# Two tiles' scores searched between down blocks, in a fourth bank that then holds the gathered sum

## The chip, the cores and the metric

The kernel runs on all 8 cores of one Trainium2 chip. Each core works on its own 512 tokens and nothing is exchanged between cores. The metric is the device time of the slowest core in microseconds (us), for one launch of the program. Engines are named as in the profile: PE is TensorE (its weight loads are PEld), DVE is VectorE, ACT is ScalarE, POOL is GpSimd, SP is SyncE, which here only issues transfers.

## The reference: what is computed

An expert layer, a small linear branch, and the same expert layer again, each on the layer-normed residual stream:

```
x = x + 0.5 * ffn(layernorm(x))
x = x + attn(layernorm(x))        # u @ W_b_rank @ W_b_state, six 2x2 butterfly levels, @ W_c_rank @ W_c_model, + D_vec * u
x = x + 0.5 * ffn(layernorm(x))

def ffn(x):                       # x: 512 tokens a core, D = 512; H = 4 heads, K = 8, DK = 64, E = 4096 experts
    q1, q2 = split(x @ Wq)        # two half queries of 64 for each head
    sim1, sim2 = q1 . keys1, q2 . keys2            # 128 scores a side, for each head
    s1, i1 = top_k(sim1, 8); s2, i2 = top_k(sim2, 8)
    scores = s1[:, None] + s2[None, :]             # 64 candidates
    final_scores, pick = top_k(scores, 8); final_indices = i1 * 128 + i2 at the picks
    hidden = silu(x . e_down[final_indices]) * relu(final_scores)
    return sum over heads and picks of hidden * e_up[final_indices]
```

## The kernel before, in words

A core's 512 tokens are four tiles of 128. There are two stages, one for each expert layer, with the branch between them.

**Two ways to the experts.** For tiles 1 to 3 the layer is computed densely: `silu(x @ e_down.T)` for all 4096 experts, in 32 *down blocks* of 128 experts, is multiplied by a *gate* (the relu'd score where the expert was picked, else zero), and 32 *up blocks* multiply the result with `e_up`. For tile 0 the 33 *picks* (32 picked rows and one shared row) are gathered from DRAM by POOL: DVE multiplies a row with x and sums it (`project`, line 820), ACT takes silu and weights it (`pick_hidden`, 550 and 553), and DVE adds the weighted up row to a running sum (`add`, 829 and 836). The sum is in `acc` in SBUF for the first picks, and from pick `DOWN_PICKS` on in `acc_p`, bank 3 of the PSUM tensor `B`.

**High and low parts.** Every product of two fp32 operands is done as three matmuls (`three`, 988), of high and low parts. ACT makes the high part of a weight block (`weights_high`, 505), POOL or DVE the low part (`weights_low`, 385 and 866); for hidden blocks it is `hidden_high` (582) on ACT and `hidden_low` on POOL (392) or, every sixth, on DVE (849). A weight block's slot comes round every `NW` = 6 blocks.

**PSUM.** There are eight banks. `O` (four) holds in turn the scores, the gates (two batches of two banks) and the outputs. `B` (four) holds queries and transposes, then the down blocks in rotation (`B[:, i % 4]`), then in the up phase x of tile 0 (`xs_p`, bank 2) and the sum (`acc_p`, bank 3).

**The search.** For each tile and each pair of heads (`HALVES`, eight of them) PE makes the scores of one bank, and DVE takes the best 8 of four rows of 128 (`best`: 697 values, 706 places). A tile's ten `merge` steps then combine both sides. Before the down phase all eight halves are searched, with the merge of tile 1 between them.

**Gates.** Twelve batches, four for each of tiles 1 to 3. DVE makes one-hots of a batch (`one_hots`: 796, 802, 807), with merge steps of the following tiles between; ACT spreads one of them (`place_values`, 543), PE multiplies them (`gates`, 1036), ACT copies the part for down blocks to come (`gates_copy`, 533), and DVE multiplies the part for blocks already done (`gates_mult`, 858). Blocks after a tile's last batch are gated by POOL (443) or DVE (843). `GATES_AT` says before which down block each batch stands; other constants follow from it. `CUT` is the block from which a tile's gates come ahead of the silu. `AHEAD_AT` is the down block from which hidden blocks are prepared for the up phase, `AHEAD` how many blocks that leaves. `DOWN_PICKS` is how many picks are projected in the down phase.

**Order.** Every engine has one order of instructions, written out by hand in these loops, and waits on semaphores. Nothing is scheduled by a tool.

## Time and profile before

| | before |
|---|---|
| median of 3 runs (lowest to highest) | 446.17 us (444.61 to 446.82) |
| the profiled execution | 448.88 us, of which the slowest core (core 2) spans 447.3 us |
| spans of the eight cores | 437.5 to 447.3 us, granted clock 0.969 to 0.980 |
| busy share of core 2's span | PE 87%, PEld 77%, DVE 79%, ACT 51%, POOL 55% |
| down phase from the first gates to the last, stage 0 and 1 | 63.0 to 139.1 us and 290.0 to 355.8 us |
| up blocks, stage 0 and 1 | 149.8 to 229.8 us and 366.1 to 444.1 us |

The trace is of the slowest core. A row in order of time gives the start, how long the group of merged instructions took, engine, line, operation, output<-input, count, and in brackets the idle time before it with what ended it. PE's ends are modelled. The 1.6 us between span and time lie outside the first and last instruction.

### The profile page before, as it was taken

To read this page: it belongs to the slowest core of one execution; us is meant where nothing else is said; L and a number is where in the kernel's file an instruction comes from. 1 tells how busy PE (TensorE), PEld (TensorE's weight loads), DVE (VectorE), ACT (ScalarE), POOL (GpSimd) and SP (SyncE) were. 2 spreads that over 40 slices of the span, in tenths; PEclk is the share of its full clock that TensorE was granted. 3 is DMA by queue.
4 is the path that set the end of the run, shared out by engine and by line. 5 is a ranking of instruction groups with operands and counts; after the bars stand their busy time and mean duration, and the time that the engine had idled before them with its cause. 6 is when DMAs were issued, how large, how long until landed. Compare 5 with 4: busy or idle time off the path is not lost.

```text
span 447.3 us, 8563 instructions; the slowest of 8 cores (437.5 to 447.3 us)
## 1 busy us (share of the span) xinstructions
PE 389.0 (87%) x2173; PEld 345.1 (77%) x2173; DVE 355.3 (79%) x840; ACT 228.4 (51%) x573; POOL 245.7 (55%) x244
## 2 busy tenths in 40 slices
PE   5798739879898979899869999799999996989887
PEld 5798639879888857667757889799999994767765
DVE  2699946998476989999874589848756598899995
ACT  2333327557646555656622313567776655565561
POOL 3827996486855679889521100001415155989872
PEclk9899959989998999999989999989999999999999
DMA  7407554576444435455360122715544432434542
GB/s 187 135 1 202 177 151 132 134 221 215 126 155 124 130 117 153 147 166 189 132 228 8 48 96 73 249 58 188 194 153 144 151 114 96 128 123 138 171 148 95
DMA packets 30065, 62.59 MB, mean 140 GB/s; under 512 B 9707, under 2 KB 10347, under 8 KB 30016
## 3 DMA queue, kind: packets, MB, share of 16 engines
q1 hardware_dynamic: 20512, 54.05, 37.8%
q0 software_dynamic: 9504, 7.98, 6.7%
q8 instruction: 19, 0.31, 0.3%
q14 instruction: 30, 0.25, 0.2%
HBM read 79.21 MB, written 9.44 MB: 198 GB/s over the span
## 4 chain that ended last, share of the span: by engine, by line
PE 39%; DVE 17%; issue 15%; DMA 12%; ACT 8%; POOL 7%; DVEq 0%; ACTq 0%; SPq 0%; POOLq 0%
PE B L988 22%; PE O L1036 8%; DMA rows<-experts,idx 6%; PE O L988 5%; DMA raw<-weights 4%; DVE w L866 4%; DVE rows L820 3%; DVE B L836 3%; ACT w L505 3%; POOL hs L392 3%; ACT hot L543 3%; DMA hid<-query_weights 2%; POOL w L385 2%; DVE gated L802 1%; PE O L1100 1%
## 5 line engine op out<-in xcount | busy, mean ns | idle before, releaser
L988 PE MATMUL O<-w,hs 128*128 128x512 f32 x576 | 138.8, 395 | 16.7 <-POOL hs L392 9.3
L988 PEld LDWEIGHTS O<-w,hs 128*128 128x128 f32 x576 | 105.6, 188 | 48.6 <-issue 27.4
L988 PE MATMUL B<-xT,w 128*128 128x384 f32 x768 | 141.2, 340 | 0.0
L988 PEld LDWEIGHTS B<-xT,w 128*128 128x128 f32 x768 | 133.9, 190 | 0.1
L406 POOL DMA_INDIRECT rows<-experts,idx x64 | 79.3, 1239 | 60.2 <-DVE share L766 37.2
L505 ACT CAST w<-raw 128x512 fp32r<-128x512 f32 x128 | 78.3, 616 | 26.2 <-DMA raw<-weights 17.9
L385 POOL TENSOR_TENSOR w<-raw,w 128x512 fp32r<-128x512 f32 x36 | 49.2, 1378 | 49.8 <-ACT w L505 49.4
L1036 PE MATMUL O<-hot 128*128 128x128 f32 x384 | 53.8, 300 | 22.9 <-ACT hot L543 19.1
L1036 PEld LDWEIGHTS O<-hot 128*128 128x128 f32 x384 | 51.0, 212 | 26.8 <-issue 26.8
L392 POOL TENSOR_TENSOR hs<-hid,hs 128x384 fp32r<-128x384 f32 x56 | 59.7, 1069 | 14.2 <-ACT hs L582 13.0
L866 DVE TENSOR_TENSOR w<-raw,w 128x512 fp32r<-128x512 f32 x60 | 60.6, 1011 | 2.5 <-ACT w L505 2.5
L543 ACT COPY hot<-gated 32x256 f32<-32x256 f32 x96 | 38.7, 403 | 17.1 <-DVE gated L802 16.2
L858 DVE TENSOR_TENSOR hid<-hid,O 128x288 f32<-128x288 f32 (+2 forms) x24 | 16.3, 680 | 36.9 <-ACT hid L563 29.1
L550 ACT ACTIVATE hval<-hval 128x1 f32<-128x1 f32 x66 | 13.4, 203 | 57.4 <-DVE rows L820 55.2
L443 POOL TENSOR_TENSOR hid<-hid,tmp 128x128 f32<-128x128 f32 (+1 forms) x28 | 20.6, 757 | 36.9 <-ACT hid L533 33.6
L820 DVE SCALAR_TENSOR_TENSOR rows<-rows,B 128x512 f32<-128x512 f32 x50 | 33.8, 677 | 3.3 <-DMA rows<-experts,idx 3.3
L836 DVE SCALAR_TENSOR_TENSOR B<-rows,hval,B 128x512 f32<-128x512 f32 x48 | 35.7, 743 | 0.0
L582 ACT CAST hs<-hid 128x384 fp32r<-128x384 f32 x64 | 32.0, 503 | 0.2 <-issue 0.2
L807 DVE TENSOR_TENSOR hot<-iota,pick 128x1024 f32<-128x1024 f32 x24 | 31.1, 1295 | 0.0
L836 DVE SCALAR_TENSOR_TENSOR acc<-rows,hval,acc 128x512 f32<-128x512 f32 x14 | 21.2, 1511 | 12.4 <-ACT hval L553 12.4
L988 PE MATMUL B<-xT,wq 128*128 128x256 f32 x192 | 25.5, 293 | 6.2 <-DVE xT L681 6.2
L988 PEld LDWEIGHTS B<-xT,wq 128*128 128x128 f32 x192 | 24.6, 201 | 7.4 <-issue 7.4
(99 smaller groups left out, 407.4 us busy)
## 6 DMA issues: line engine op xcount, KB each, us to landing
raw<-weights SPq DMA_DIRECT2D x64, 512.0 KB
lows<-w SPq DMA_DIRECT2D x16, 512.0 KB, 5.2
w<-lows SPq DMA_DIRECT2D x16, 512.0 KB, 5.3
xres<-x SPq DMA_DIRECT2D x4, 256.0 KB, 5.6
hid<-query_weights SPq DMA_DIRECT2D x2, 512.0 KB, 7.8
rows<-last_expert POOLq DMA_DIRECT2D x2, 512.0 KB
rows<-experts,idx POOLq DMA_INDIRECT x64
y<-xres SPq DMA_DIRECT2D x4, 256.0 KB, 2.1
```

The costliest lines, as they stand in the source:

```text
L385: pool.tensor_tensor(slot[:, L, :], raw[:, n // 2 % NR, n % 2, :], slot[:, H, :].bitcast(F32), ALU.subtract).then_inc(split_pool, 1)
L392: pool.tensor_tensor(slot[:, L, :], hid[:, u, :], slot[:, H, :].bitcast(F32), ALU.subtract).then_inc(hid_low_pool, 1)
L406: pool.indirect_dma_start(slot, None, experts_d, bass.IndirectOffsetOnAxis(ap=idx[:, k - 1:k], axis=0), bounds_check=last_expert, oob_is_e ...
L505: act.copy(w[:, n % NW, H, :], raw[:, p % NR, n % 2, :]).then_inc(w_high, 1)
L543: ins = act.copy(hot1[rows_of, n % 2, q, :, :], gated1[rows_of, n % 2, :, :])
L582: act.copy(hs[:, u % NH, H, :], hid[:, u, :]).then_inc(hid_high, 1)
L807: dve.tensor_tensor(hot2[:, n % 2, :, :], iota2[:].unsqueeze(1).to_broadcast([P, GB, P]), picks[:, 1, :].unsqueeze(2).to_broadcast([P, GB, ...
L820: dve.scalar_tensor_tensor(out=down_row, in0=down_row, scalar=1.0, in1=xs_row, op0=ALU.mult, op1=ALU.mult, accum_out=hval[:, 0, k:k + 1]). ...
L836: dve.scalar_tensor_tensor(out=sum_out, in0=up_row, scalar=hval[:, 2, k:k + 1], in1=sum_in, op0=ALU.mult, op1=ALU.add).then_inc(added, 1)
L866: dve.tensor_tensor(slot[:, L, :], raw[:, n // 2 % NR, n % 2, :], slot[:, H, :].bitcast(F32), ALU.subtract).then_inc(split_dve, 1)
L988: ins = pe.matmul(out, lhs(a), rhs(b), start=first and k == 0, stop=last and k == 2)
L1036: ins = pe.matmul(out[:, g, :], hot2[:, n % 2, g, :], hot1[:, n % 2, :, g, :], start=True, stop=True)
```

## The change

- `GATES_AT` becomes `[8, 11, 14, 16, 19, 20, 22, 23, 25, 26, 28, 29]`; it was `[8, 9, 11, 13, 15, 16, 18, 20, 22, 23, 25, 27]`. So `CUT` goes from 9, 16, 23 to 9, 20, 26, `AHEAD_AT` from 28 to 30, `AHEAD` from 4 to 2, `DOWN_PICKS` from 8 to 6, and the first gather from down block 11 to 14. DVE gates 6 blocks a stage, not 9, and POOL 17, not 14.
- Only the four halves of tiles 1 and 0 are searched ahead of the down phase. Those of tiles 2 and 3 (in the new order (2,0), (2,1), (3,0), (3,1)) are computed by PE before down block 7 and before gate batches 1, 2 and 3, all into bank 3 of `B`, each after the search before it; DVE searches them after the one-hots of batch 0 and, for the others, after the gates are multiplied in batches 1, 2 and 3.
- Down blocks rotate over three banks of `B`, and the sum of the gathered rows is in bank 3 of `B` from the first pick on; `acc` is gone.
- Where only one tile's columns wait for gates, `tmp` is used as 15 slots of 128 columns. On POOL the gating of a step stands ahead of its weight remainder.

```diff
-GATES_AT = [8 + n * 7 // 4 for n in range(BATCHES)]
+GATES_AT = [8, 11, 14, 16, 19, 20, 22, 23, 25, 26, 28, 29]
+DOWN_BANKS = 3
...
+        tmp1 = tmp[:].rearrange("p j n -> p (j n)").rearrange("p (j n) -> p j n", n=P)
...
-        HALVES = [(1, 0), (0, 0), (1, 1), (0, 1), (2, 0), (3, 0), (2, 1), (3, 1)]
+        HALVES = [(1, 0), (0, 0), (1, 1), (0, 1), (2, 0), (2, 1), (3, 0), (3, 1)]
+        FIRST_HALVES = 4
...
+        LATE_AT = GATES_AT[0] - 1
...
+        def sims_of(t, h2):
+
+            out = O[:, bank(t, h2), :] if HALVES.index((t, h2)) < FIRST_HALVES else B[:, DOWN_BANKS, :]
+            return out
+
+        def values_of(i):
+
+            if gated_first(i) == 1:
+                return tmp1[:, i % (NTMP * ND), :]
+            return tmp[:, i % NTMP, 0:gated_first(i) * P]
...
             for s in range(STAGES):
                 for i in range(STEPS):
+                    gates_of(s, i)
                     if i + NW not in DVE_ITEMS and (s == 0 or i + NW >= STEPS):
                         weights_low(s * ITEMS + i + NW)
-                    gates_of(s, i)
                     gathers(s, i)
...
-                    first = act.activation(hid[:, i, a * P:], B[:, i % 4, a * P:DT], ACT.Silu)
+                    first = act.activation(hid[:, i, a * P:], B[:, i % DOWN_BANKS, a * P:DT], ACT.Silu)
...
-                    dve.tensor_scalar(acc[:], up_row, hval[:, 2, k:k + 1], None, ALU.mult).then_inc(added, 1)
+                    dve.tensor_scalar(acc_p, up_row, hval[:, 2, k:k + 1], None, ALU.mult).then_inc(added, 1)
                 else:
                     dve.wait_ge(added, n)
-                    if k == DOWN_PICKS:
-                        dve.wait_ge(silu_done, (s + 1) * STEPS)
-                    sum_in = acc[:] if k <= DOWN_PICKS else acc_p
-                    sum_out = acc[:] if k < DOWN_PICKS else acc_p
-                    dve.scalar_tensor_tensor(out=sum_out, in0=up_row, scalar=hval[:, 2, k:k + 1], in1=sum_in,
+                    dve.scalar_tensor_tensor(out=acc_p, in0=up_row, scalar=hval[:, 2, k:k + 1], in1=acc_p,
...
                 for n in range(BATCHES):
                     one_hots(s, *divmod(n, NB))
+                    if n == 0:
+                        best(s, *HALVES[FIRST_HALVES])
                     if n:
                         gates_mult(s, *divmod(n - 1, NB))
+                    if 0 < n < len(HALVES) - FIRST_HALVES:
+                        best(s, *HALVES[FIRST_HALVES + n])
...
-                if i >= 4:
-                    pe.wait_ge(silu_done, s * STEPS + i - 3)
+                if i >= DOWN_BANKS:
+                    pe.wait_ge(silu_done, s * STEPS + i - DOWN_BANKS + 1)
...
                 for i in range(STEPS):
+                    if i == LATE_AT:
+                        scores(s, *HALVES[FIRST_HALVES])
                     for t, b in batches_before(i):
+                        if t == 0 and b:
+                            scores(s, *HALVES[FIRST_HALVES + b])
                         gates(s, t, b)
                     down(s, i)
```

PE, stage 0, from the last queries (`B<-xT,wq`) on: `O<-keys,hs` or `B<-keys,hs` are scores, `B<-xT,w` down blocks (12 matmuls each), `O<-hot` a batch of gates. Before:

```order
L988 MATMUL B<-xT,wq 128x256 x48
L988 MATMUL O<-keys,hs 128x256 x24
L988 MATMUL B<-xT,w 128x384 x96
L1036 MATMUL O<-hot 128x128 x8
L988 MATMUL B<-xT,w 128x384 x12
```

The same place after:

```order
L1007 MATMUL B<-xT,wq 128x256 x48
L1007 MATMUL B<-xT,w 128x384 x84
L1007 MATMUL B<-keys,hs 128x256 x6
L1007 MATMUL B<-xT,w 128x384 x12
L1057 MATMUL O<-hot 128x128 x8
L1007 MATMUL B<-xT,w 128x384 x36
L1007 MATMUL B<-keys,hs 128x256 x6
```

Four halves of scores have gone from between the queries and the down blocks; one stands after seven down blocks, and the next after three more behind the first gates.

DVE, stage 0, batch 3 of the gates: `hid<-hid,O` is `gates_mult`, `MAX` and `MAX_INDEX` a search, the rest one-hots (`eq`, `gated`, `hot`) with merge steps (`s`, `i`) between. Before:

```order
L858 TENSOR_TENSOR hid<-hid,O 128x9x4x8
L796 TENSOR_TENSOR eq<-iota,pick 128x256
L753 TENSOR_TENSOR s<-s,i 128x256 x2
L802 TENSOR_TENSOR gated<-eq,pick 128x256
L756 TENSOR_REDUCE i<-s 128x64
L807 TENSOR_TENSOR hot<-iota,pick 128x1024
```

The same place after:

```order
L873 TENSOR_TENSOR hid<-hid,O 128x9x4x8
L716 MAX v<-B 128x8 x4
L725 MAX_INDEX i<-v,B 128x8 x4
L815 TENSOR_TENSOR eq<-iota,pick 128x256
L772 TENSOR_TENSOR s<-s,i 128x256 x2
L821 TENSOR_TENSOR gated<-eq,pick 128x256
L775 TENSOR_REDUCE i<-s 128x64
L826 TENSOR_TENSOR hot<-iota,pick 128x1024
```

A search of bank 3 of `B` now stands between the multiplied gates of one batch and the one-hots of the next.

DVE, stage 0, after the last batch: `hid<-hid,tmp` gates a block, `w<-raw,w` is `weights_low`, the two `SCALAR_TENSOR_TENSOR` are `add` and `project`. Before:

```order
L858 TENSOR_TENSOR hid<-hid,O 128x23x4x8
L843 TENSOR_TENSOR hid<-hid,tmp 128x384 x5
L866 TENSOR_TENSOR w<-raw,w 128x512
L836 SCALAR_TENSOR_TENSOR acc<-rows,hval,acc 128x512
L820 SCALAR_TENSOR_TENSOR rows,hval<-rows,xs 128x512
L843 TENSOR_TENSOR hid<-hid,tmp 128x384
```

The same place after:

```order
L873 TENSOR_TENSOR hid<-hid,O 128x26x4x8
L858 TENSOR_TENSOR hid<-hid,tmp 128x384 x4
L881 TENSOR_TENSOR w<-raw,w 128x512
L851 SCALAR_TENSOR_TENSOR B<-rows,hval,B 128x512
L839 SCALAR_TENSOR_TENSOR rows,hval<-rows,xs 128x512
L858 TENSOR_TENSOR hid<-hid,tmp 128x384
```

The sum is in bank 3 of `B`, one gating less stands here, and this round of four instructions comes twice, not four times, before the up phase.

## Rows read from the trace of the kernel before

**Rows 1.** The page, part 5: groups: count | busy us, mean ns | idle before
```profile
L820 DVE SCALAR_TENSOR_TENSOR rows<-rows,B 128x512 f32<-128x512 f32 x50 | 33.8, 677 | 3.3 <-DMA rows<-experts,idx 3.3
...
L836 DVE SCALAR_TENSOR_TENSOR B<-rows,hval,B 128x512 f32<-128x512 f32 x48 | 35.7, 743 | 0.0
...
L836 DVE SCALAR_TENSOR_TENSOR acc<-rows,hval,acc 128x512 f32<-128x512 f32 x14 | 21.2, 1511 | 12.4 <-ACT hval L553 12.4
```

**Rows 2.** Waits of the whole run: us in total, times, longest us
```profile
PE O L1036 <- ACT hot L543: 19.1, 8, 10.2
...
PE O L988 <- POOL hs L392: 9.3, 13, 2.1
```

**Rows 3.** PE in order of time, stage 0, first and last gates
```profile
63.03 3.75 PE L1036 MATMUL O<-hot 128*128 128x128 f32 x16 [10.23 <-ACT hot L543]
...
66.44 3.17 PE L988 MATMUL B<-xT,w 128*128 128x384 f32 x12
...
135.92 3.22 PE L1036 MATMUL O<-hot 128*128 128x128 f32 x16 [2.10 <-DVE hid L858]
```

**Rows 4.** PE in order of time, stage 1 down phase
```profile
270.26 16.81 PE L988 MATMUL B<-xT,w 128*128 128x384 f32 x96
...
289.96 3.61 PE L1036 MATMUL O<-hot 128*128 128x128 f32 x16 [2.88 <-ACT hot L543]
...
302.40 1.95 PE L1036 MATMUL O<-hot 128*128 128x128 f32 x16
...
308.34 1.95 PE L1036 MATMUL O<-hot 128*128 128x128 f32 x16
...
353.78 2.02 PE L1036 MATMUL O<-hot 128*128 128x128 f32 x16 [0.60 <-DVE hid L858]
```

**Rows 5.** PE in order of time, stage 1 up phase
```profile
366.05 4.28 PE L988 MATMUL O<-w,hs 128*128 128x512 f32 x18
...
431.62 12.50 PE L988 MATMUL O<-w,hs 128*128 128x512 f32 x54 [1.25 <-DVE hs L849]
```

**Rows 6.** ACT in order of time, before first gates of stage 0; block 28, stage 1
```profile
60.64 0.61 ACT L505 CAST w<-raw 128x512 fp32r<-128x512 f32 x1
...
61.15 1.64 ACT L543 COPY hot<-gated 32x256 f32<-32x256 f32 x4
...
360.12 0.49 ACT L561 ACTIVATE tmp<-B 128x384 f32<-128x384 f32 x1 [1.08 <-PE B L988]
...
361.73 0.29 ACT L553 ACTIVATE hval<-hval,share 128x1 f32<-128x1 f32 x1
```

**Rows 7.** DVE in order of time, queries and searches of stage 1
```profile
258.00 0.88 DVE L697 MAX8 v<-O 128x8 f32<-128x128 f32 x4
...
260.07 0.87 DVE L697 MAX8 v<-O 128x8 f32<-128x128 f32 x4
...
266.44 0.69 DVE L688 TENSOR_TENSOR hs<-B,hs 128x512 fp32r<-128x512 f32 x1 [1.56 <-ACT hs L519]
```

**Rows 8.** DVE in order of time, stage 1, end of down phase and up phase
```profile
369.84 1.94 DVE L836 SCALAR_TENSOR_TENSOR acc<-rows,hval,acc 128x512 f32<-128x512 f32 x1
...
377.08 0.75 DVE L836 SCALAR_TENSOR_TENSOR acc<-rows,hval,acc 128x512 f32<-128x512 f32 x1 [1.14 <-ACT hval L553]
...
378.22 0.68 DVE L820 SCALAR_TENSOR_TENSOR rows<-rows,B 128x512 f32<-128x512 f32 x1
...
390.37 0.68 DVE L820 SCALAR_TENSOR_TENSOR rows<-rows,B 128x512 f32<-128x512 f32 x1
...
392.85 0.67 DVE L820 SCALAR_TENSOR_TENSOR rows<-rows,B 128x512 f32<-128x512 f32 x1
```

**Rows 9.** POOL in order of time, two instructions of the up loop
```profile
389.39 1.28 POOL L406 DMA_INDIRECT rows<-experts,idx  x1 [0.16 <-issue]
...
390.70 1.02 POOL L392 TENSOR_TENSOR hs<-hid,hs 128x384 fp32r<-128x384 f32 x1
```

**Rows 10.** DVE in order of time, last sum of stage 0
```profile
223.42 0.74 DVE L836 SCALAR_TENSOR_TENSOR B<-rows,hval,B 128x512 f32<-128x512 f32 x1
```

More of the change, by code:

```diff
@@ L558, in silu @@
                 if a:
-                    if i - NTMP >= CUT[0]:
-                        act.wait_ge(*gated(s, i - NTMP))
-                    first = act.activation(tmp[:, i % NTMP, 0:a * P], B[:, i % 4, 0:a * P], ACT.Silu)
+                    if a == 1:
+                        before = i - NTMP * ND
+                    else:
+                        before = max(i - NTMP, CUT[1] - 1)
+                    if before >= CUT[0]:
+                        act.wait_ge(*gated(s, before))
+                    first = act.activation(values_of(i), B[:, i % DOWN_BANKS, 0:a * P], ACT.Silu)
                 if a < ND:
-                    first = act.activation(hid[:, i, a * P:], B[:, i % 4, a * P:DT], ACT.Silu)
+                    first = act.activation(hid[:, i, a * P:], B[:, i % DOWN_BANKS, a * P:DT], ACT.Silu)
                 first.then_inc(silu_done, 1)
@@ L693, in best_values @@
                 dve.wait_ge(sim_done, half_no(s, t, h2) + 1)
-                sims = O[:, bank(t, h2), :].rearrange("p (h s k) -> p h s k", h=2, s=2)
+                sims = sims_of(t, h2).rearrange("p (h s k) -> p h s k", h=2, s=2)
                 for h in range(2):
@@ L702, in best_places @@
                 dve.wait_ge(best_c, half_no(s, t, h2) * 2 + 1)
-                sims = O[:, bank(t, h2), :].rearrange("p (h s k) -> p h s k", h=2, s=2)
+                sims = sims_of(t, h2).rearrange("p (h s k) -> p h s k", h=2, s=2)
                 for h in range(2):
@@ L716, in best_and_merge @@
                 k = 0
-                for t, h2 in HALVES[first:]:
+                for t, h2 in HALVES[first:FIRST_HALVES]:
                     for step in (best_values, best_places):
@@ L1013, in scores @@
                 j = HALVES.index((t, h2))
-                if j >= 4:
-                    pe.wait_ge(best_c, (half_no(s, *HALVES[j - 4]) + 1) * 2)
+                if j > FIRST_HALVES:
+                    pe.wait_ge(best_c, (half_no(s, *HALVES[j - 1]) + 1) * 2)
+                elif j == FIRST_HALVES:
+                    pe.wait_ge(q_low, (s + 1) * QUERIES)
                 elif s == 0:
@@ L1020, in scores @@
                 for h in range(2):
-                    ins = three(O[:, bank(t, h2), h * PAIR:h * PAIR + PAIR], lambda a: qT[:, a, 2 * h2 + h, t * P:t * P + P],
+                    ins = three(sims_of(t, h2)[:, h * PAIR:h * PAIR + PAIR], lambda a: qT[:, a, 2 * h2 + h, t * P:t * P + P],
                                 lambda b: keys[:, b, 2 * h2 + h, :], True, True)
@@ L1032, in gates @@
                 else:
-                    pe.wait_ge(best_c, (s + 1) * 2 * NT * 2)
+                    pe.wait_ge(best_c, (s * len(HALVES) + FIRST_HALVES) * 2)
                 out = O[:, 2 * (n % 2):2 * (n % 2) + 2, :].rearrange("p a x -> p (a x)").rearrange("p (g y) -> p g y", g=GB)
@@ L1049, in down @@
                 for c in range(KC):
-                    ins = three(B[:, i % 4, 0:DT], lambda a: w[:, n % NW, a, c * P:c * P + P],
+                    ins = three(B[:, i % DOWN_BANKS, 0:DT], lambda a: w[:, n % NW, a, c * P:c * P + P],
                                 lambda b: xT[:, b, c, P:], c == 0, c == KC - 1)
@@ L1113, in branch_out @@
                 pe.matmul(B[:, t, :], zT[:, t, :], M[:], start=False, stop=True).then_inc(y_done, 1)
-            def pair_scores(s, pair):
-                for t, h2 in HALVES[4 * pair:4 * pair + 4]:
-                    scores(s, t, h2)
             pe.wait_ge(consts, 1)
@@ L1128, in _ @@
             x_transposed(0, 3)
-            pair_scores(0, 0)
+            for t, h2 in HALVES[:FIRST_HALVES]:
+                scores(0, t, h2)
             queries(0, 1, 0)
             queries(0, 1, 1)
-            pair_scores(0, 1)
             for s in range(STAGES):
                 for i in range(STEPS):
+                    if i == LATE_AT:
+                        scores(s, *HALVES[FIRST_HALVES])
                     for t, b in batches_before(i):
+                        if t == 0 and b:
+                            scores(s, *HALVES[FIRST_HALVES + b])
                         gates(s, t, b)
```

6 lines of the change are left out of this document (2 added, 4 removed).

## The prediction

> **What bounds the kernel now.** I read the waits of the whole run first. PE, busy 87% of the span, waits for ACT's copies of one-hots ahead of its gate matmuls, 19.1 us, and for POOL's low parts of hidden blocks in the up phase, 9.3 us [rows 2]. So PE sets the end, and what holds it differs by phase. Then I read PE in order of time. Down phase, first to last gates: stage 0 takes 63.03 to 139.14, 76.1 us [rows 3]; stage 1 takes 289.96 to 355.80, 65.8 us [rows 4]. Eight down blocks take 16.81 us, so one is 2.10; a batch of gates and two down blocks repeat after 308.34 - 302.40 = 5.94, so a batch is 1.74 [rows 4]. Twelve batches and the 19 down blocks between them are 20.9 + 39.9 = 60.8; the slow restart adds about 2.6 (the first gates 3.75 and 3.61 where later ones take 1.95; the first down block some 0.8) [rows 3, 4]. Against this 63.4, stage 0 loses 12.7 us and stage 1 only 2.4. The same code differs because in stage 0 POOL also makes the low parts of the down weights and DVE's instructions are held meanwhile.
>
> In the up phase a block is 12.50 / 6 = 2.08 us [rows 5], 66.7 for 32; stage 1 takes 444.2 - 366.05 = 78.1 [rows 5] and loses 11.4. Between the last gates (355.80) and the end lie 88.4 us; stage 0 is alike. The loop that holds PE is DVE's: project, low weight part, add come round in 392.85 - 390.37 = 2.48 us [rows 8], POOL's gather and low part in about the same [rows 9]; both are full, PE's 2.08 is not.
>
> **Start of the down phase.** Stage 0: the first gates wait for ACT, whose copy of the one-hots starts at 61.15, right behind the high part of weight block 13 (60.64 + 0.61) [rows 6], and that block waits for its load. None of this chain is touched, so the first gates stay at 63.0. The four searches that leave DVE's queue before it gain nothing here: ACT is what comes last. Stage 1: PE may start down block 0 when the last query's low part is there, 266.44 + 0.69 = 267.1 [rows 7], not at 270.26 [rows 4]. Eight blocks 16.8, one half of scores (0.8: 6 matmuls of 256 columns, about half of a down block's 12 of 384), and the unchanged 2.9 us of ACT [rows 4] give first gates at 287.6, so 2.4 us earlier. But three halves of scores now come after the first gates in each stage, 2.4 us of PE.
>
> **Gate phase.** PE's work from the first to the last gates is now 20.9 + 21 x 2.10 + 2.4 + 2.6 = 70.0. Two of the five down blocks that followed the last gates now precede them: before stands at 139.1 + 4.2 = 143.3 and 355.8 + 4.2 = 360.0 for the same work. A search is 260.07 - 258.00 = 2.07 us [rows 7]; three of them now stand in DVE's order, each after PE's scores, with one-hots of the next batch queued behind it, and ACT and then PE's next gates wait for these. I walked it through, batch by batch, with the durations of the trace. Batches 1 to 3 have three and two down blocks ahead (8.9 and 6.8 us of PE with batch and scores); DVE needs about 4.2 us in stage 1 and 6 in stage 0 for one-hots and merges, and 2.1 for the search, so it fits. Then come four gaps of a single down block (batches 5, 7, 9, 11): there ACT's gates copy and one-hot copies (1.64 [rows 6] and about 0.6) are longer than PE's 2.10 by 0.3, and at batch 11 DVE must also wait for a weighted pick behind ACT's silu: 1.9 to 2.2. In stage 0, with merges stretched to 5 us a batch, batches 4 to 7 lose about 3.7 more. Idle: 7.0 in stage 0 (bounds 3.5, as in stage 1, and 12.7 + 3 x 2.07 = 18.9, all kept and all searches on the path); 3.5 in stage 1 (2.4 to 8.6). Last gates end at 63.0 + 70.0 + 7.0 = 140.0, gain 3.3; and at 287.6 + 70.0 + 3.5 = 361.1, loss 1.1.
>
> **Three banks.** A down block now waits for the silu of three blocks before. In stage 1 a silu starts about 0.2 us after its block and takes 0.49 [rows 6], against 4.2 us of two blocks in other banks: nothing. Before the first gates of stage 0 silus are late behind weight loads, but PE then has 10.23 us of idle [rows 3] to hide it. Cost nought; without that cover, one or two us. The Trainium skill (Perfetto Trace Analysis, Identifying Performance Opportunities) says that the same gap repeating on an engine that should be full can mean too few PSUM buffers; by that this rotation would show such gaps. The rows above give it no room, which is why it is only a rival below.
>
> **The sum in PSUM.** The 14 adds in SBUF average 1.51 us, 48 in PSUM 0.743 [rows 1]. One in SBUF takes 0.75 where POOL is quiet and 1.94 beside a POOL low part [rows 8], so it is the beside, not the size. 14 x 0.77 = 10.8 us of DVE time go, but most of it where ACT's weights or picks are waited for next. The Trainium skill (VectorE: DVE Perf Modes, The TRN2 errata) gives a PSUM source 62 cycles more than an SBUF one; by it the moved adds would each be slower by 0.06 us when undisturbed, some 0.9 us in all. The undisturbed rows, 0.75 and 0.743, do not show that.
>
> **Up phase.** Count from the last gates' end, T, in stage 1; before, the walk ends at 88.4, less the two moved blocks 84.2. ACT's round for a down block (silu, weights, hidden block, pick) takes 1.9 us, 360.12 to 362.02 [rows 6]. Block 30 ends at T + 4.2, so hidden block 0 is cast at 5.8, its low part is there at 6.9, and up block 0 starts at 6.9, not at 6.3. Block 1 starts at 9.4; the cast of block 2 stands behind pick 5, which waits for DVE's project 5 at 10.0: up block 2 starts at 12.8, 1.3 us late. DVE enters its up loop at 11.7 with pick 6; before, it entered at 378.22 - 355.80 = 22.4 with pick 8 [rows 8], or 18.2 less the moved blocks, and in the walk pick 8 also stands near 18. So DVE does not finish the picks sooner. What changes is which hidden block goes with which pick: the low parts on DVE were of blocks 8, 14, 20, 26 and are of 6, 12, 18, 24, 30, each made with four blocks' lead while the pick is now two lower. DVE reaches block 24 at 62.9 and block 30 at 76.8 (2.40 us an iteration, which is 2.48 with every sixth shorter), with 1.6 us for the first rows to land late (3.3 us in all before [rows 1]). PE waits there about 1.5, 1.6 and 1.2 us and ends two blocks later, at 76.9 + 4.2 = 81.1. Before, block 26 was the last wait (1.25 us) and six blocks, 12.50 us, came after [rows 5]. Gain 3.1 in stage 1; bounds: lost 0.8 (two more gathers and picks in the loop, 0.4 each) and won 8 (all but 3 us of the idle gone). Stage 0 is alike, but the branch starts with DVE's last sum, whose end goes from 224.16 - 143.3 = 80.8 [rows 10] to 79 after T: gain about 2.2.
>
> **Sum.** -3.3 - 2.2 + 1.1 - 3.1 = -7.5 us. The profiled execution took 448.88 us, 2.7 more than the median of the runs, and would be 441.4; from the median, 446.17 - 7.5 = 438.7.
>
> **Rivals.**
> 1. *The searches hold the gates* (the other side). With scores, search, one-hots, copy and gates in a ring, each of the three searches could land on PE's path in each stage, on top of the idle of before: 18.9 and 8.6 us of idle, not 7.0 and 3.5, so +17.0: 455.7. For it: in stage 0 DVE is what PE's gates wait for through ACT already. Against: batches 1 to 3 have the longest gaps. It decides from 9.7 us more idle than forecast on, over both gate phases. Chance 0.09.
> 2. *The up phase gains nothing*: two more picks in a full loop cancel the better end, while the gate phases do as forecast, -3.3 + 1.1: 444.0; with a little of the idle of three banks, 445. Chance 0.15.
> 3. *The up phase loses nearly all its idle*: the loop's lead is enough from the start, so PE waits 3 us, not 8, in both stages: 438.7 - 2 x 3.5 = 431.7. For it: the early waits of before stand beside adds of 1.94 us that go. Against: DVE's loop is still full. Chance 0.14.
> 4. *Three banks are too few*, silus behind the one-hot copies: a repeating 0.3 us at 20 blocks of each stage, 12 us, 450.7. Against: the rows above. Chance 0.03.
>
> **How the numbers follow.** The forecast has 0.59. What a measurement of this kernel can tell from no change is about 0.5%, 2.2 us. Range: 431.5 to 446, which takes in rivals 2 and 3 and leaves out 1, 4 and the ends. Faster than 443.9: the forecast but for a twentieth of it, rival 3, and a third of rival 2, 0.75; slower (448.4 or more): rivals 1 and 4, 0.12; same: the rest, 0.13.
>
> **What would show it.** Stage 0's first gates still near 63 us with PE idle about 10 before; stage 1's 2.4 us earlier. No add near 1.5 us. From last gates to the end 81 us in stage 1, PE's last wait ahead of up block 30. Idle before gates at the single gaps, most at batch 11. I am wrong if the gates of batches 2 to 5 wait over 2 us each (rival 1), or if up blocks still wait 11 us (rival 2).

## The result and the profile after

The changed kernel takes **459.88 us** (median of 4 runs, 456.54 to 466.48), the kernel before beside it 446.15 (4 runs, 444.61 to 446.82): ratio **1.03, 95% interval 1.02 to 1.04**. The forecast was 438.7, faster. It is 14 us slower, and missed by 21. (Ratios here and below leave out runs in which one die was clearly slower than the other, so they need not be those of the medians.)

First the list of cores of the changed kernel: span and mean granted TensorE clock.

```profile
core 0: 449.8 us, clock 0.911
...
core 5: 461.1 us, clock 0.843
core 6: 449.8 us, clock 0.962
core 7: 445.6 us, clock 0.966
```

Before, all eight cores had 0.969 to 0.980 and spans of 437.5 to 447.3. Now only cores 6 and 7 look like that; 0 to 3 have 0.901 to 0.911, 4 and 5 have 0.843 and 0.845. The row of the granted clock on the page's 40 slices, of core 5, says when:

```profile
PEclk9999878888888788888899998788888778888887
```

Now PE in order of time behind the first gates of stage 0, on core 5 and then on core 7. They do the same work at the same moment, as before did [rows 3]: start, duration, idle before.

```profile
59.56 3.75 PE L1057 MATMUL O<-hot 128*128 128x128 f32 x16 [9.22 <-ACT hot L558]
62.96 6.79 PE L1007 MATMUL B<-xT,w 128*128 128x384 f32 x36
69.59 0.97 PE L1007 MATMUL B<-keys,hs 128*128 128x256 f32 x6
70.39 2.31 PE L1057 MATMUL O<-hot 128*128 128x128 f32 x16
72.43 7.36 PE L1007 MATMUL B<-xT,w 128*128 128x384 f32 x36
```

```profile
60.24 3.60 PE L1057 MATMUL O<-hot 128*128 128x128 f32 x16 [9.60 <-ACT hot L558]
63.59 6.51 PE L1007 MATMUL B<-xT,w 128*128 128x384 f32 x36
69.94 0.87 PE L1007 MATMUL B<-keys,hs 128*128 128x256 f32 x6
70.65 1.95 PE L1057 MATMUL O<-hot 128*128 128x128 f32 x16
72.35 6.49 PE L1007 MATMUL B<-xT,w 128*128 128x384 f32 x36
```

Up to 62.9 they agree. Then core 5 turns slow in every row: three down blocks take 7.36 us and not 6.49, a batch of gates 2.31 and not 1.95. The table of stretches gives the granted clock (third figure from the end), core 5 first, then core 7:

```profile
66.00:70.00 4.00, 4.00 (x26) 4.00 (x25) 0.45 (x1) 2.19 (x6) 3.85 (x8) 0.97 0.60 206
70.00:72.00 2.00, 2.00 (x18) 2.00 (x17) 1.23 (x7) 0.91 (x3) 1.59 (x2) 0.81 0.54 150
150.00:225.00 75.00, 72.87 (x268) 58.38 (x269) 71.22 (x123) 43.74 (x124) 60.14 (x53) 0.80 0.49 151
```

```profile
66.00:70.00 4.00, 4.00 (x25) 4.00 (x24) 0.45 (x1) 2.55 (x6) 3.85 (x8) 1.00 0.54 175
70.00:72.00 2.00, 2.00 (x20) 2.00 (x19) 0.98 (x6) 1.06 (x3) 1.46 (x2) 1.00 0.57 189
150.00:225.00 75.00, 68.08 (x283) 52.19 (x282) 70.33 (x125) 44.43 (x124) 57.56 (x50) 0.98 0.51 159
```

The granted clock of core 5 falls to 0.81 of full speed at about 70 us. So does that of cores 0 to 4, all between 69.2 and 71.1 us, each counted from its core's own start, and core 1 although it had come back from half clock (0.50, the 1.2 GHz level) only 3 us before. On core 5 it stays there until 232 us, 163 us in all, but for 3.4 us at 0.50. Cores 4 and 5 fall again at 298 us, behind the first gates of stage 1, to the end. The profile before has no such stretch; the same windows of its core 2:

```profile
70.00:72.00 2.00, 2.00 (x19) 2.00 (x18) 1.63 (x4) 1.13 (x3) 1.85 (x5) 1.00 0.63 115
150.00:225.00 75.00, 67.25 (x280) 50.69 (x280) 71.10 (x121) 43.52 (x121) 59.14 (x52) 1.00 0.48 146
```

The rest is the schedule, and answers to the rows shown of before. The adds [rows 1] on the page:

```profile
L851 DVE SCALAR_TENSOR_TENSOR B<-rows,hval,B 128x512 f32<-128x512 f32 x64 | 47.7, 745 | 10.7 <-ACT hval L568 10.7
```

All 64 take 745 ns on average; none is near 1.5 us (the longest on any core takes 0.76). The waits of core 7 [rows 2]:

```profile
PE O L1057 <- ACT hot L558: 20.0, 8, 9.6
...
PE O L1007 <- POOL hs L407: 8.9, 9, 2.5
```

These hardly moved. PE's last wait of stage 1 [rows 5], on core 7, stands ahead of up block 30, as forecast:

```profile
436.61 4.54 PE L1007 MATMUL O<-w,hs 128*128 128x512 f32 x18 [1.25 <-DVE hs L864]
```

### The profile page after: what moved, and what is told of

The parts are those of the page before. It is cut to its first block, busy times and chain, and to the rows that moved or that the text cites. A ratio compares the mean times of both kernels' runs of the same rounds, so it can differ in the third digit from the quotient of the medians.

```text
span 461.1 us, 8561 instructions; the slowest of 8 cores (445.6 to 461.1 us)
## 1 busy us (share of the span) xinstructions
PE 421.6 (91%) x2173; PEld 382.1 (83%) x2173; DVE 343.4 (74%) x832; ACT 229.6 (50%) x579; POOL 253.4 (55%) x252
## 4 chain that ended last, share of the span: by engine, by line
PE 74%; DVE 9%; issue 7%; ACT 5%; DMA 2%; POOL 2%; ACTq 0%; SPq 0%; DVEq 0%; POOLq 0%
PE O L1007 32%; PE B L1007 29%; PE O L1057 9%; ACT hot L558 2%; DMA hid<-query_weights 2%; DVE rows L839 1%; ACT w L520 1%; DVE lay L790 1%; PE O L1121 1%; PE B L1129 1%; DVE xT L700 1%; PE B L1134 1%; DVE eq L815 1%; POOL w L400 1%; POOL hs L407 1%
## 5 line engine op out<-in xcount | busy, mean ns | idle before, releaser
L1007 PE MATMUL O<-w,hs 128*128 128x512 f32 x576 | 154.8, 437 | 6.4 <-POOL hs L407 6.4
L1007 PE MATMUL B<-xT,w 128*128 128x384 f32 x768 | 155.2, 363 | 4.5 <-DVE hs L707 3.2
L1007 PEld LDWEIGHTS O<-w,hs 128*128 128x128 f32 x576 | 125.6, 219 | 34.7 <-issue 9.2
L1007 PEld LDWEIGHTS B<-xT,w 128*128 128x128 f32 x768 | 146.1, 211 | 5.7 <-issue 5.7
L1057 PE MATMUL O<-hot 128*128 128x128 f32 x384 | 59.7, 322 | 17.1 <-ACT hot L558 17.1
L1057 PEld LDWEIGHTS O<-hot 128*128 128x128 f32 x384 | 56.8, 234 | 20.1 <-issue 20.0
L851 DVE SCALAR_TENSOR_TENSOR B<-rows,hval,B 128x512 f32<-128x512 f32 x64 | 47.7, 745 | 10.7 <-ACT hval L568 10.7
L458 POOL TENSOR_TENSOR hid<-hid,tmp 128x128 f32<-128x128 f32 (+1 forms) x34 | 28.8, 867 | 47.9 <-ACT hid L548 42.7
L558 ACT COPY hot<-gated 32x256 f32<-32x256 f32 x96 | 38.7, 403 | 14.4 <-DVE gated L821 13.5
L580 ACT ACTIVATE tmp<-B 128x128 f32<-128x128 f32 (+2 forms) x46 | 16.6, 361 | 29.7 <-PE B L1007 27.5
L548 ACT COPY hid<-O 128x736 f32<-128x736 f32 (+2 forms) x24 | 12.6, 525 | 33.9 <-PE O L1057 33.9
```

The source lines that it names most:

```text
L558: ins = act.copy(hot1[rows_of, n % 2, q, :, :], gated1[rows_of, n % 2, :, :])
L851: dve.scalar_tensor_tensor(out=acc_p, in0=up_row, scalar=hval[:, 2, k:k + 1], in1=acc_p, op0=ALU.mult, op1=ALU.add).then_inc(added, 1)
L1007: ins = pe.matmul(out, lhs(a), rhs(b), start=first and k == 0, stop=last and k == 2)
L1057: ins = pe.matmul(out[:, g, :], hot2[:, n % 2, g, :], hot1[:, n % 2, :, g, :], start=True, stop=True)
```

## The experiments

For each kernel I read PE in order of time and took four durations: from the first to the last gates ("gates") and from there to the last up block ("up"), in both stages. The table has means over the cores that kept their clock (all eight unless said), and times as medians.

```
                                 us      gates 0  up 0   gates 1  up 1
before                           446.15   75.1    90.0    65.5    88.4
forecast for the change          438.7    77.0    83.6    73.5    81.1
after, cores 6 and 7             459.88   79.2    88.8    75.6    83.8
after, core 5 (fallen)                    82.8    90.0    82.9    87.8
e1  bank and sum only            441.8    73.6    88.4    66.0    87.0
e3  all but the places           441.07   73.6    88.7    67.9    86.7
e6  late end, no three in a row  444.08   77.7    88.4    70.7    84.3
e9  after, idle filled           450.34   78.4    88.9    72.7    83.8
e10 e3, idle filled              439.94   72.5    88.5    66.7    86.7
```

Where the last gates are at down step 29 and not 27 (forecast, after, e6, e9), "gates" holds 4.2 us more of down blocks and "up" 4.2 less. Each run has its clocks; a pair of cores (0 and 1, 2 and 3, ...) is called fallen where its mean was under 0.95. How often a pair falls differs between the chips: the kernel before had 4 of 44 and 5 of 72 pairs fallen on the chip of e1 to e8, 12 of 116 on that of e9 to e12, and 15 of 44 on that of e13 and e14.

### The change taken apart: e1, e2, e3, and the change again: e4

e1 is before with the three-bank rotation and the sum in the fourth bank from its first pick:

```
-                    first = act.activation(hid[:, i, a * P:], B[:, i % 4, a * P:DT], ACT.Silu)
+                    first = act.activation(hid[:, i, a * P:], B[:, i % DOWN_BANKS, a * P:DT], ACT.Silu)
-                    sum_in = acc[:] if k <= DOWN_PICKS else acc_p
-                    sum_out = acc[:] if k < DOWN_PICKS else acc_p
-                    dve.scalar_tensor_tensor(out=sum_out, in0=up_row, ..., in1=sum_in,
+                    dve.scalar_tensor_tensor(out=acc_p, in0=up_row, ..., in1=acc_p,
```

> The kernel before, with down blocks in three banks of B and the sum of the gathered rows in the fourth from the first pick on; order and places as before. Theory A (three down blocks in a row behind the first gates let the granted clock fall to 0.81): the clock stays near 0.97 on all cores, as before. Theory B (any relief of the waits in the end of the down phase, by the cheaper adds, lets it fall): some cores fall under 0.92. Both: adds at 0.75 us instead of 1.51 take 1 to 2 us off the start of each up phase, so 442 to 445 us where the clock holds; if the adds are hidden, 446.

Measured: 441.8 us (6 runs, 441.0 to 443.04), ratio 0.991 (0.987 to 0.994), no pair fallen. Bank and sum alone win 1.5 to 1.7 us in three of the four phases and lose 0.5 in the fourth.

e2 is before with the new places, and the two edits that these need (silu slots, POOL's order):

```
-GATES_AT = [8 + n * 7 // 4 for n in range(BATCHES)]
+GATES_AT = [8, 11, 14, 16, 19, 20, 22, 23, 25, 26, 28, 29]
```

> The kernel before with only the new places of the gate batches (and the 15 slots for silu values that they need); all searches ahead of the down phase, four banks, the sum in SBUF. Theory A: the clock falls to 0.81 from about 70 us on, on most cores, in most runs, mean clock 0.84 to 0.91, time 455 to 465 us. Theory B: the clock stays at 0.97 and the time is within 4 us of before; at the full clock the late places cost some 3 us at the single gaps and at the start of the up phase.

Measured: 464.85 us (7 runs, 460.01 to 471.21), ratio 1.036 (1.028 to 1.045). 20 of 28 pairs fallen, some in every run. The places alone do it.

e3 is the changed kernel with that one line undone, so that searches, fourth bank and sum stay:

```
-GATES_AT = [8, 11, 14, 16, 19, 20, 22, 23, 25, 26, 28, 29]
+GATES_AT = [8 + n * 7 // 4 for n in range(BATCHES)]
```

> The changed kernel with the places of the gate batches as before: searches moved, three banks, sum in the fourth bank. Theory A: the clock stays near 0.97. With one and two down blocks between the first batches, the search, one-hots and copies do not fit, so PE waits some 1.5 to 3 us at batches 1 to 3 in each stage: 446 to 454 us. Theory B: the clock falls here too, on some cores to 0.90, and the time is 455 or more.

Measured: 441.07 us (6 runs, 438.6 to 449.46), ratio 0.988 (0.983 to 0.992), two pairs fallen in one run. PE's idle in the gate phases is 4.6 to 6.8 us in stage 0 and 1.7 in stage 1, so the three searches fit even between the old places; my 1.5 to 3 us of waits there were wrong. Stage 1 starts its gates 2.2 us earlier and spends 1.9 us more on the scores that moved behind them: moving the search wins nothing beyond e1.

e4 is the changed kernel, unaltered, beside e1 to e3.

> The changed kernel once more, on the same chip as the three others and in the same hour. If the fallen clock belongs to this kernel, its mean clock is under 0.92 on at least one pair of cores in most runs, and the time 455 to 467; if it was a matter of that chip or hour, the clock is 0.97 on all cores and the time 445 to 450.

Measured: 465.69 us (8 runs, 457.76 to 474.41), ratio 1.026 (1.020 to 1.033), 23 of 32 pairs fallen, in every run, though not always the same pairs. The kernel before, beside these four: 447.28 (11 runs), 4 of 44 pairs fallen. Their mean clocks, 0.90, are those of the fallen pairs here, so it seems to have the same fall, seldom; no trace of it shows one.

### What in the places brings the fall: e5 to e8

Four lists of places in the changed kernel:

```
after: GATES_AT = [8, 11, 14, 16, 19, 20, 22, 23, 25, 26, 28, 29]
e5:    GATES_AT = [8, 11, 12, 14, 15, 16, 18, 20, 22, 23, 25, 27]
e6:    GATES_AT = [8, 9, 11, 13, 15, 17, 19, 21, 23, 25, 27, 29]
e7:    GATES_AT = [8, 9, 12, 15, 16, 18, 19, 21, 23, 25, 27, 29]
e8:    GATES_AT = [8, 10, 12, 14, 15, 16, 18, 20, 22, 23, 25, 27]
```

> The changed kernel with its gates at down steps 8, 11, 12, 14, 15, 16, 18, 20, 22, 23, 25, 27: one stretch of three down blocks, right behind the first gates; from the sixth batch on as before the change. Theory A (three down blocks in a row behind the first gates, after the slow restart, are what makes the granted clock fall to 0.81): this one stretch is enough; several pairs of cores show a mean granted clock of 0.84 to 0.91 and the time is 450 to 465 us. Theory C (it is how little the gates interrupt PE over the whole gate phase): the clock stays at 0.97 and the time is that of the search alone, 440 to 442 us.

Measured: 457.44 us (6 runs, 455.67 to 465.86), ratio 1.025 (1.017 to 1.032), 20 of 24 pairs fallen. One stretch of three, right behind the first gates, is enough. In the profiled run all eight cores fell in stage 0; core 0, PE in order of time:

```profile
62.01 3.75 PE L1057 MATMUL O<-hot 128*128 128x128 f32 x16 [8.70 <-ACT hot L558]
65.41 6.99 PE L1007 MATMUL B<-xT,w 128*128 128x384 f32 x36
72.23 0.97 PE L1007 MATMUL B<-keys,hs 128*128 128x256 f32 x6
73.03 2.30 PE L1057 MATMUL O<-hot 128*128 128x128 f32 x16
```

> The changed kernel with its gates at 8, 9, 11, 13, 15, 17, 19, 21, 23, 25, 27, 29: the last gates stand at 29 as in the change (two down blocks are left behind them, and six picks are made before), but never more than two down blocks in a row. Theory A: the clock stays at 0.97 on all cores, and the time shows what the late end alone is worth in the up phase: from the last gates to the end 81 us in stage 1 if the working of the prediction holds, 84 to 85 if the two moved down blocks are all that goes; so 436 to 441 us. Theory C: the gates interrupt PE as seldom as in the change, the clock falls to 0.81, and the time is over 450 us.

Measured: 444.08 us (10 runs, 443.03 to 470.0), ratio 0.995 (0.992 to 0.998), 2 of 40 pairs fallen, both in one run. With one down block behind the first gates and two in a row after it the clock holds, though the gates end as late as in the change. The late end itself wins nothing: with the two moved down blocks counted in (4.2 us), the up phases take 92.6 and 88.5 us, where e3, with the old places, has 88.7 and 86.7, and the gate phases are only 0.1 and 1.4 us shorter. This accounts for the 3 us by which e6 is behind e3. In stage 1 its up phase takes 84.3 us, the 84.2 of before less the moved blocks, and not the 81 of the forecast.

> The changed kernel with its gates at 8, 9, 12, 15, 16, 18, 19, 21, 23, 25, 27, 29: two stretches of three down blocks, but a batch later than in the change, behind a second batch that follows the first after one down block. Theory A in its narrow form (only right behind the first gates): clock 0.97, 436 to 442 us. In its wide form (three in a row anywhere near the restart): clock falls on two or more pairs of cores, 450 to 465 us.

Measured: 458.42 us (4 runs, 457.43 to 459.45), ratio 1.028 (1.021 to 1.034), 6 of 16 pairs fallen. Wide and narrow form are both half right: in the profiled run no core fell behind the first gates, but cores 2 and 3 fell together at 104 to 105 us, behind a wait that had brought core 3 to half clock. Core 3:

```profile
95.26 3.75 PE L1057 MATMUL O<-hot 128*128 128x128 f32 x16 [4.88 <-DVE hot L826]
98.67 5.05 PE L1007 MATMUL B<-xT,w 128*128 128x384 f32 x24
103.56 2.16 PE L1057 MATMUL O<-hot 128*128 128x128 f32 x16
105.46 2.63 PE L1007 MATMUL B<-xT,w 128*128 128x384 f32 x12
110.03 3.58 PE L1057 MATMUL O<-hot 128*128 128x128 f32 x16 [1.94 <-ACT hot L558]
```

Again idle, half clock (until 100 us), then down blocks: the two blocks from 98.67 take 5.05, not 4.41, since they begin at half clock; the gates of 103.56 are slower than 1.95, the one block from 105.46 takes 2.63 where 2.33 is full clock. These two cores stayed at 0.81 until 263 us, the last section comes back to this.

> The changed kernel with its gates at 8, 10, 12, 14, 15, 16, 18, 20, 22, 23, 25, 27: two down blocks behind the first gates, where before there was one and in the change three; the end as before the change. Theory A: two are not enough, clock 0.97, 440 to 442 us. If the fall comes by degrees with the length of the stretch, one or two pairs of cores fall in some runs, and the time is 445 to 455 us.

Measured: 445.24 us (10 runs, 443.86 to 464.95), ratio 0.998 (0.996 to 1.001), 33 of 40 pairs fallen, some in every run. Two in a row right behind the first gates already do it; e6 had two in a row as well, but one batch later. But in the profiled run they fall in stage 0 alone, and that costs little: cores 0 to 5 take 76.8 and 90.3 us in its gate and up phase, cores 6 and 7 74.7 and 88.6. Less idle makes up the rest (1.7 us in the gates where cores 6 and 7 have 6.5; none in the up phase where they have 7.1). Where PE has waits, a slower PE mostly uses them up.

### Whether the idle ahead is part of it: e9, e10, e13

e9 is the changed kernel with matmuls of a down block's shape in PE's idle ahead of the first gates, into the free down bank:

```
+FILLER = [4, 1]
+            def filler(s):
+                pe.wait_ge(silu_done, s * STEPS + GATES_AT[0] - DOWN_BANKS + 1)
+                for _ in range(FILLER[s]):
+                    for c in range(KC):
+                        three(B[:, GATES_AT[0] % DOWN_BANKS, 0:DT], lambda a: xT[:, a, c, 0:P],
+                              lambda b: xT[:, b, c, P:], c == 0, c == KC - 1)
```

> The changed kernel, with TensorE kept busy in the idle ahead of the first gates: matmuls of a down block's shape on the transposed input, into the down bank that is free there, four blocks' worth in stage 0 (8.4 of 9 us of idle) and one in stage 1 (2.1 of 2.9). They add to the computation and change no result. Theory A1 (the fall to 0.81 needs the restart from half clock ahead of the stretch of three down blocks): the gates start at full clock (1.95 us, not 3.75), no pair of cores falls, mean clock 0.97 or more, and the time is that of the places without the fall less about 2.5 us of restart in each stage: 440 to 446 us. Theory A2 (the stretch alone does it, or the more PE works the worse): pairs fall as before or earlier, 455 to 468 us.

Measured: **450.34 us** (10 runs, 445.89 to 459.78), ratio 1.007 (1.004 to 1.010), 3 of 40 pairs fallen (12 of 116 for the kernel before beside it); in the profiled run none, though all places are those of the change. Core 0, PE in order of time:

```profile
52.64 8.56 PE L1008 MATMUL B<-xT 128*128 128x384 f32 x48 [1.36 <-ACT hid L583]
61.04 1.95 PE L1058 MATMUL O<-hot 128*128 128x128 f32 x16
62.74 6.49 PE L1008 MATMUL B<-xT,w 128*128 128x384 f32 x36
69.06 0.87 PE L1008 MATMUL B<-keys,hs 128*128 128x256 f32 x6
69.78 1.95 PE L1058 MATMUL O<-hot 128*128 128x128 f32 x16
71.48 6.49 PE L1008 MATMUL B<-xT,w 128*128 128x384 f32 x36
```

No idle, no half clock, and full clock through both stretches of three: more work for PE did not bring the fall.

e13 keeps the idle and adds some work all the same (`FILLER = [2, 0]`).

> The changed kernel with filler matmuls only in stage 0 and only two blocks' worth (4.2 us), so that some 4.8 us of idle and the restart from half clock stay between them and the first gates; none in stage 1. If it is the restart that lets the stretch of three down blocks bring the clock down, pairs of cores fall to 0.81 behind the first gates of stage 0 again, as without filler: mean clock 0.84 to 0.91 on most cores, 455 to 466 us. If added work ahead of the gates is what keeps the clock up, they stay at 0.97: 450 us.

Measured: 462.97 us (5 runs, 454.62 to 474.12), 15 of 20 pairs fallen, some in every run. The kernel before, beside it, had 15 of 44 pairs fallen too (454.48 us), so neither the time nor the count tells much, and only the place in the trace bears on the question. In the profiled run cores 2 to 7 fell at 68 to 71 us, behind the first gates, and cores 6 and 7 once more at 366 us, in the three down blocks behind the last gates of stage 1, which had waited 3.0 us. Core 4:

```profile
53.03 4.40 PE L1008 MATMUL B<-xT 128*128 128x384 f32 x24
60.81 2.02 PE L1058 MATMUL O<-hot 128*128 128x128 f32 x16 [3.38 <-ACT hot L559]
62.59 6.57 PE L1008 MATMUL B<-xT,w 128*128 128x384 f32 x36
68.99 0.97 PE L1008 MATMUL B<-keys,hs 128*128 128x256 f32 x6
69.79 2.30 PE L1058 MATMUL O<-hot 128*128 128x128 f32 x16
```

So added work ahead did not by itself keep the clock up where idle stayed. And it corrects my theory in one point: core 4 ran its first gates at full clock (2.02 us) and fell, core 0 ran them at half clock (3.64 us) and did not. A core's own half clock is not needed (core 5, the other of its pair, had it: 3.45 us). All 48 falls in the profiles have idle of PE shortly ahead of them, 2.2 to 10.2 us, on all cores at much the same moment. But that the idle is a cause is not shown as firmly as the part of the places: e9 and e13 ran on different chips, and this one let the kernel before fall in 15 of 44 pairs, where the chip of e9 had 12 of 116. The few falls with filled idle (3 pairs in e9, 2 in e10, 14 in e14 below) are in runs without a profile, so what came ahead of them stays open.

e10 is e3 with the filler of e9.

> The same filler matmuls in the version with the gates' old places (search and sum in the fourth bank), which ran at full clock. Theory A1: still no fall, and the restart from half clock is gone (first gates 1.95 us instead of 3.75, the down block behind them 2.1 instead of 3): 2.5 us less in each stage, 435 to 438 us. Theory A2: more work of TensorE brings the fall here too: 450 us or more.

Measured: **439.94 us** (7 runs, 439.46 to 458.02), ratio 0.987 (0.984 to 0.989), the fastest median of all, though its ratio can't be told from the 0.988 of e3; 2 of 28 pairs fallen, in one run. The gate phases are 1.1 and 1.2 us shorter than in e3, not 2.5: in stage 0 PE's idle grew by 1.0 us (5.4 to 6.4), and in stage 1 the restart had cost less (on core 7 the first gates and the block behind them go from 3.24 and 2.85 us to 2.02 and 2.33).

### The late end at full clock: e11, e12, e14

e11 and e12 alter e6. e11 gives DVE the low parts of before:

```
-DVE_HIDDEN = list(range(AHEAD + LEAD - 1, STEPS, DVE_STEP))
+DVE_HIDDEN = list(range(LEAD + 3, STEPS, DVE_STEP))
```

> The version with gates at 8, 9, 11, 13 ... 29 (no three down blocks in a row, late end, full clock, 444.1 us), with DVE making the low parts of hidden blocks 8, 14, 20 and 26, as before the change, in place of 6, 12, 18, 24 and 30. If the up phase of that version is held by the numbers that DVE's low parts fall on (its last waits are 1.25 us each ahead of blocks 18, 24 and 30), its last wait moves to block 26 and one goes: up phase 1.2 to 2 us shorter in each stage, 441 to 442 us. If the full loops of DVE and POOL set it whatever the numbers, nothing changes: 444 us; POOL then has a low part more and it may be 1 us longer.

Measured: 443.81 us (10 runs, 442.0 to 446.65), ratio 0.995 (0.992 to 0.998). Up phase of stage 1 83.9 against 84.3, of stage 0 87.6 against 88.4: the numbers are worth 0.4 and 0.8 us, not 1.2 to 2.

e12 has POOL make hidden blocks' low parts ahead of the gathers from step `AHEAD_AT` on:

```
+                    if i < AHEAD_AT:
+                        gathers(s, i)
                     if i >= AHEAD_AT and i - AHEAD_AT not in DVE_HIDDEN:
                         hidden_low(s, i - AHEAD_AT)
+                    if i >= AHEAD_AT:
+                        gathers(s, i)
```

> The version with gates at 8, 9, 11, 13 ... 29, with POOL making hidden blocks' low parts 0 and 1 ahead of gathers 7 and 8 in its order, not behind them. If POOL's order holds the start of the up phase (up block 0 starts 8.3 to 9 us after the last gates, where the working of the prediction had 6.9), it starts 1.1 to 1.3 us earlier, and the end comes by 0 to 1.2 us earlier in each stage, as far as the later gather does not hold DVE's picks: 442 to 444 us.

Measured: 444.32 us (10 runs, 442.89 to 450.06), ratio 0.995 (0.993 to 0.997). Up block 0 of stage 1 starts 7.2 to 7.5 us behind the last gates, where e6 has 8.3 to 8.5, but the phase is only 0.5 shorter (83.8 against 84.3). The start is not what holds it.

e14 is e10 with the last gates one step earlier: `GATES_AT = [8, 9, 11, 13, 14, 16, 18, 19, 21, 23, 24, 26]`.

> The version with search, fourth bank and filler (439.9 us), with its gates at 8, 9, 11, 13, 14, 16, 18, 19, 21, 23, 24, 26: the last gates one down step earlier, so that one more down block stands behind them. If a later end costs time (444.1 us with it at 29 against 441.1 at 27, without filler), an earlier one may win 1 us: 438 to 440. If DVE's one-hots and merges then hold the gates in stage 0 instead, its idle grows by 2 us and more: 440 to 443 us.

Measured, beside e13: 458.73 us (8 runs, 448.95 to 463.27), ratio 1.022 (1.013 to 1.031), 14 of 32 pairs fallen. The one run without a fallen pair, the profiled one, took 448.95. Its phases are 74.0, 90.8, 68.2 and 90.0 us; e10's, with the down block moved (2.1), would be 70.4, 90.6, 64.6 and 88.8. It loses 3.6 us in the gates of each stage, and the earlier end wins nothing. The falls matter for another reason: with the idle filled and one down block behind the first gates, the pairs fell about as often (14 of 32) as those of the kernel before beside it (15 of 44). On this chip neither kept the clock up.

## Why the prediction was wrong, step by step

**The clock was never questioned.** Every duration of the sum came from rows at a granted clock of 1.00, and the slow restart was counted only as gates of 3.75 us. That what follows the restart could run at 0.81 was in no term and no rival. It is the step that failed first and the largest miss: 459.88 with the fall, 450.34 where the idle was filled, 9.5 us apart, though at 1.007 of the kernel before the change wins nothing there either. (Not all of that is the fall: the filler also shortens the two gate phases by 3.6 us, 78.4 and 72.8 against 79.2 and 75.6.) By rows: cores 4 and 5, fallen in both stages, have spans of 460.1 and 461.1 against 449.8 and 445.6 on cores 6 and 7. Falling in stage 0 costs 4.8 us (82.8 + 90.0 against 79.2 + 88.8), in stage 1, with less idle to fill, 11.3. The places do it (e2, e5, e8; not e3, e6); that the idle ahead of the first gates has a part in it is what e9 against e13 suggests. The Trainium skill (TensorE: Matmul & The Clock Gate, Part 1, the note on the peak-current limiter) names a third clock level of 13/16, which is 0.8125; the rows' 0.81 agrees. It has the whole die go down; here one pair of a die fell while the other stayed (cores 4 and 5 without 6 and 7), and the measurement decides.

**Start of the down phase: right.** First gates of stage 0 at 59.6 to 63.2 us with 6.6 to 9.6 of idle; those of stage 1 38.2 us behind the query matmuls, not 40.4: 2.2 earlier, 2.4 forecast.

**Gate phase: idle right, work too small.** On cores 6 and 7 idle was 6.5 us in stage 0 (forecast 7.0) and 3.6 in stage 1 (3.5), and batch 11 is the place. But the phases took 79.2 and 75.6, not 77.0 and 73.5. I counted one slow restart, and there are two: in stage 1 the wait at batch 11 brings another, in stage 0 the wait of 1.80 us at batch 5 does (its gates, at 100.92 us on core 7, take 3.59; those of batch 11, behind 3.06 us of idle, 2.02). Core 7, PE, stage 1:

```profile
353.75 3.62 PE L1057 MATMUL O<-hot 128*128 128x128 f32 x16 [3.00 <-ACT hot L558]
357.13 6.51 PE L1007 MATMUL B<-xT,w 128*128 128x384 f32 x36
...
365.65 2.30 PE L1007 MATMUL O<-w,hs 128*128 128x512 f32 x9 [2.01 <-POOL hs L407]
```

3.62 us where gates at full clock take 1.95. The term "3.5 us idle" should have been 3.6 idle and 1.7 of restart; 0.3 us more are not accounted for.

**Three banks: right.** Nothing repeats; e1 and e3 with three banks are faster.

**The sum in PSUM: right in size, wrong in what it frees.** 0.745 us each, as the undisturbed rows said. I counted nothing for it on the path; in e1, where nothing else but the rotation changed, the kernel wins some 4 us (ratio 0.991). Yet it gives part back: what the adds no longer suffer beside POOL, their neighbours on SBUF do. On the mean of the eight cores, from before to e1, the 16 adds that had the sum in SBUF take 9.4 us less in the whole run (21.4 to 12.0), but the 16 projections of SBUF rows take 2.4 more (13.2 to 15.6) and the 60 low weight parts 3.9 more (61.5 to 65.4). In the change, core 7, DVE behind the last gates of stage 1:

```profile
363.79 0.75 DVE L851 SCALAR_TENSOR_TENSOR B<-rows,hval,B 128x512 f32<-128x512 f32 x1 [0.29 <-ACT hval L568]
364.45 1.61 DVE L839 SCALAR_TENSOR_TENSOR rows<-rows,xs 128x512 f32<-128x512 f32 x1
...
366.47 2.08 DVE L881 TENSOR_TENSOR w<-raw,w 128x512 fp32r<-128x512 f32 x1
...
371.81 0.68 DVE L839 SCALAR_TENSOR_TENSOR rows<-rows,B 128x512 f32<-128x512 f32 x1
```

POOL's rows beside them, the same core:

```profile
364.50 1.00 POOL L407 TENSOR_TENSOR hs<-hid,hs 128x384 fp32r<-128x384 f32 x1
...
366.97 1.02 POOL L407 TENSOR_TENSOR hs<-hid,hs 128x384 fp32r<-128x384 f32 x1
```

Before, the add at this place took 1.94 [rows 8] and the projection behind it 0.68. Time and again it is the instruction with its operands in SBUF that is long beside POOL; that the two hinder each other is read from such rows, and no run takes POOL's work away.

**Up phase: the step that failed here is DVE's entry into its loop.** The forecast had it at T + 11.7 (T the end of the last gates); it is 371.81 - 357.37 = 14.4. Of these 2.7 us the two stretched instructions account for (1.61 - 0.68) + (2.08 - 0.69) = 2.3. All that follows is 2.7 late: the up phase of stage 1 took 83.8, not 81.1; the last sum of stage 0 ended 81.6 us behind the last gates, not 79 (core 7, 220.75 - 139.11), later than the 80.8 of before [rows 10]. In stage 0 the branch then made PE wait: ahead of the first transposes 2.53 us on core 7, 0.48 there before, and half clock behind it. So the up phase of stage 0 took 88.8 where 83.6 was forecast. Against before, less the moved blocks (85.8 and 84.2), that is +3.0 and -0.4. Rival 2, "the up phase gains nothing", was the right case for stage 1 and too kind to stage 0. e11 and e12 show that neither the numbers of DVE's low parts nor the start of block 0 explain it (0.4 and 0.5 us in stage 1); the late DVE is what is left, read from rows and not tried by itself.

**The sum again.** Misses at full clock: 2.2 + 5.2 + 2.1 + 2.7 = 12.2, so 450.9, and the fall brings it to 459.9. That e9 measured 450.34 is in part luck, as its filler takes the first restarts out, which 450.9 has in it. Rival 1 (455.7, chance 0.09) stood on the right side for a wrong reason: the searches added no idle to the gate phases, 5.4 and 1.7 us in e3 against 8.2 and 2.0 in e1.

## What to carry to other kernels

Before moving dense TensorE work next to an idle stretch on all cores, look at the granted clock around each restart and give a chance of its own to the clock's falling; if it falls, break the run of dense blocks right behind the restart with sparser work (e6 against the change), and try filling the idle ahead (e9). When an operation leaves a shared memory, look for the instruction that takes its place beside the other engine, and price a wait at a boundary with the restart behind it. Nearly all of what can be won here is won by e1, the fourth bank alone (ratio 0.991); e3 (0.988) and e10 (0.987), with the searches moved and the idle filled, are at most a little faster. The late places are what to leave out.
